# Which partial sum in DRAM the last tiles of a mixture of experts add into, and who reports the sums

**Profiler page.** How to read it: one execution, slowest core, us unless ns; L and a number is a source line. 1 busy time by engine, 2 the same in 40 slices (tenths; PEclk the granted TensorE clock), 3 DMA queues, 4 the chain that set the end, 5 groups by cost and what they waited for, 6 DMA issues and landing times.

```text
span 493.2 us, 8597 instructions
## 1 busy us (share of the span) xinstructions
PE 426.5 (86%) x2082; PEld 315.6 (64%) x2082; DVE 303.7 (62%) x1162; ACT 194.7 (39%) x502; POOL 286.3 (58%) x226
## 2 busy tenths in 40 slices
PE   0937999999999598999999999999999999999600
PEld 0727758757767446777777777777777777777400
DVE  3999899999886586444444444444444444444166
ACT  3631734733641420444444444444444444444300
POOL 3000028778878777777877666666666666666700
PEclk9986999999999589999999999999999999999855
DMA  6999922332569887988777666666666666666599
GB/s 245 385 354 392 404 95 95 126 114 84 173 234 315 310 295 240 269 236 175 132 128 129 118 117 118 116 118 118 118 116 112 118 116 114 115 116 105 67 359 333
DMA packets 59501, 91.56 MB, mean 186 GB/s; under 512 B 6836, under 2 KB 50228, under 8 KB 59188
## 3 DMA queue, kind: packets, MB, share of 16 engines
q1 hardware_dynamic: 35743, 55.07, 33.6%
q0 software_dynamic: 20160, 29.11, 32.2%
q10 hardware_dynamic: 3541, 6.73, 4.0%
HBM read 47.87 MB, written 43.02 MB: 184 GB/s over the span
## 4 chain that ended last, share of the span: by engine, by line
PE 61%; DVE 15%; POOL 9%; DMA 7%; issue 5%; ACT 2%; DVEq 0%; SPq 0%; POOLq 0%
PE bank L1261 25%; PE bank L1280 18%; POOL expert_lists L447 9%; PE bank L1250 5%; PE bank L1271 4%; DVE arena L724 4%; PE bank L1108 2%; DMA arena<-token_sums 2%; DVE arena L702 2%; DMA token_sums<-shd_sb,dest 2%; PE bank L1142 1%; PE bank L1120 1%; DMA payload<-expert_lists 1%; DMA rows<-x 1%; DVE arena L736 1%
## 5 line engine op out<-in xcount | busy, mean ns | idle before, releaser
L447 POOL DMA_INDIRECT expert_lists<-payload,slots x96 | 114.2, 1190 | 94.4 <-DVE slots L829 65.3
L1261 PE MATMUL bank<-wgu,work 128*128 x432 | 145.7, 460 | 1.3 <-DVE work L1035 1.3
L1280 PE MATMUL bank<-wd,work 88*128 x432 | 111.0, 379 | 0.0
L1053 DVE TENSOR_TENSOR work<-work,bank 128x176 f32<-128x176 f32 x108 | 36.4, 337 | 119.2 <-ACT work L599 119.2
L1261 PEld LDWEIGHTS bank<-wgu,work 128*128 128x128 f32 x432 | 73.5, 190 | 24.4 <-issue 1.6
L599 ACT ACTIVATE work<-bank 128x176 f32<-128x176 f32 x108 | 34.2, 317 | 111.4 <-PE bank L1261 111.4
L1280 PEld LDWEIGHTS bank<-wd,work 88*128 88x128 f32 x432 | 73.3, 190 | 6.0 <-issue 0.2
L459 POOL DMA_INDIRECT token_sums<-shgu_sb,dest x35 | 54.5, 1558 | 28.3 <-ACT shgu_sb L614 18.9
L1035 DVE COPY work<-bank 128x256 f32<-128x256 f32 x108 | 45.8, 424 | 25.9 <-PE bank L1250 25.6
L459 POOL DMA_INDIRECT token_sums<-q_sb,dest x28 | 43.6, 1558 | 22.9 <-ACT q_sb L614 17.7
L724 DVE TENSOR_TENSOR arena<-arena,q_sb 128x448 f32<-128x448 f32 (+7 forms) x120 | 45.5, 453 | 0.4 <-ACT arena L510 0.4
(11 more groups left out here) (171 smaller groups left out, 545.0 us busy)
## 6 DMA issues: line engine op xcount, KB each, us to landing
payload<-expert_lists SPq DMA_DIRECT2D x108, 152.0 KB, 2.6
expert_lists<-blank SPq DMA_DIRECT2D x1, 5016.0 KB, 23.4
wgu<-w_gu SPq DMA_DIRECT2D x1, 4928.0 KB, 18.9
wgu<-w_gu SPq DMA_DIRECT2D x7, 704.0 KB
arena<-token_sums SPq DMA_DIRECT2D x9, 512.0 KB, 8.2
wd<-w_down SPq DMA_DIRECT2D x4, 704.0 KB
wd<-w_down ACTq DMA_DIRECT2D x7, 352.0 KB
token_sums<-blank SPq DMA_DIRECT2D x1, 2304.0 KB, 26.5
```

What stands on the lines that cost most here:

```text
L447: nc.gpsimd.indirect_dma_start(lists, bass.IndirectOffsetOnAxis(ap=slots[:, g % 2, b, k:k + 1], axis=0), pay[g % 2][:, b, :], None).then_i ...
L1053: nc.vector.tensor_tensor(win(work, H_AT + t % 2 * M, [[1, M]]), win(work, SG_AT + t % 2 * M, [[1, M]]), bank[2 + t % 2][:, M:2 * M], ALU. ...
L1261: last = nc.tensor.matmul(bank[2 + t % 2][:, 0:2 * M], xT_half(t, k), wgu[:, bass.ds(e * WGU_E + k * 2 * M, 2 * M)], start=(k == 0), stop= ...
L1280: last = nc.tensor.matmul(bank[6 + t % 2][:, 0:L], hT_half(t, c), wd[:, bass.ds(e * WD_E + c * L, L)], start=(c == 0), stop=(c == 1))
```

**Old kernel.**

| | us |
|---|---|
| median of 3 executions | 496.17 |
| lowest, highest | 495.06, 497.85 |
| the profiled execution, its own time | 495.06 |
| its span in the profile | 493.2 |

**Reference program.**

```python
def _L0_ffn_ref(x, w_router, corr_bias, gate_w, up_w, down_w, sh_gate_w, sh_up_w, sh_down_w):
    ...
    combine = jnp.zeros((T, E), dtype=x.dtype).at[jnp.arange(T)[:, None], topk_idx].add(topk_w)
    g = jnp.einsum('th,ehm->etm', xf, gate_w)
    u = jnp.einsum('th,ehm->etm', xf, up_w)
    eo = jnp.einsum('etm,emh->eth', jax.nn.silu(g) * u, down_w)
    routed = jnp.einsum('te,eth->th', combine, eo)
    shared = jax.nn.silu(xf @ sh_gate_w) * (xf @ sh_up_w) @ sh_down_w
    return (routed + shared).reshape(b, s, h)
x = x + jnp.tanh(g_xattn[0]) * _L0_xattn_ref(ctx_2048, ctx_2048, _layernorm(x, axis=-1), L0_xattn_ssm_kernel, L0_xattn_D, 8)
x = x + jnp.tanh(g_ffn[0]) * _L0_ffn_ref(_layernorm(x, axis=-1), ...)
```

**Modification.** From tile 96 on, tiles add into sums 0, 1, 2, 1, and so on; in the last block, 104 adds into sum 0, 105 into sum 1, 106 into sum 2, 107 into sum 1. A tile waits for the latest of the four tiles ahead of it that adds into the same sum. The sums are closed in the order 0, 2, 1. VectorE, after its last tile, waits for the adds of tiles 104 and 106 and reports sums 0 and 2; GpSimd waits for 107 and reports sum 1.

```diff
+LAST_TURN, CLOSING = (0, 1, 2, 1), (0, 2, 1)
...
+        def sum_of(t):
+
+            return t % S if t < 4 * (SURE + 1) else LAST_TURN[t % 4]
+
+        def before_in_sum(t):
+
+            return max((u for u in range(max(0, t - 4), t) if sum_of(u) == sum_of(t)), default=None)
+
+        def last_in_sum(n, i):
+
+            return max(u for u in range(4 * n, 4 * n + 4) if sum_of(u) == i)
...
-            for i in range(S):
-                sp.wait_ge(all_added, i + 1)
+            for k, i in enumerate(CLOSING):
+                if k < S - 1:
+                    sp.wait_ge(all_added, k + 1)
+                else:
+                    sp.wait_ge(all_closed, 1)
...
             def add_tile(t):
                 pool.wait_ge(t_y_copied, t + 1)
                 pool.wait_ge(t_picked, t + 1)
-                if t >= S:
-
-                    pool.wait_ge(t_added[(t - S) % NX], nth(t - S))
+                earlier = before_in_sum(t)
+                if earlier is not None:
+
+                    pool.wait_ge(t_added[earlier % NX], nth(earlier))
...
             def adds_end(n):
-                for i in range(S):
-                    for u in range(4 * n, 4 * n + 4):
-                        if u % S == i:
-                            pool.wait_ge(t_added[u % NX], nth(u))
-                    pool.sem_inc(all_added, 1)
+                u = last_in_sum(n, CLOSING[-1])
+                pool.wait_ge(t_added[u % NX], nth(u))
+                pool.sem_inc(all_closed, 1)
...
-                                        tile_dump[:, t:t + 1], float(t % S * SUM_ROWS), ALU.max, ALU.add)
+                                        tile_dump[:, t:t + 1], float(sum_of(t) * SUM_ROWS), ALU.max, ALU.add)
...
             def steps_end(n):
                 times(n * 4 + 3)
+                dve.wait_ge(t_h, n * 4 + 4)
+                for i in CLOSING[:-1]:
+                    u = last_in_sum(n, i)
+                    dve.wait_ge(t_added[u % NX], nth(u))
+                    dve.sem_inc(all_added, 1)
...
-            for i in range(S - 1):
+            for k, i in enumerate(CLOSING[:-1]):
                 for c, (lo, hi) in enumerate(CHUNKS):
                     dve.wait_ge(sums_in[i][c], 16)
-                    if i:
-                        dve.wait_ge(f_added, (i - 1) * len(CHUNKS) + c + 1)
+                    if k:
+                        dve.wait_ge(f_added, (k - 1) * len(CHUNKS) + c + 1)
```

More of the change, by code:

```diff
@@ L207, in build @@
         t_masked, t_picked = sem("t_masked"), sem("t_picked")
-        all_added = sem("all_added")
+        all_added, all_closed = sem("all_added"), sem("all_closed")
         t_added = [sem(f"tile_added{i}") for i in range(NX)]
@@ L246, in more_blocks @@
                 more_blocks(eng, last, n + 1, ending, next_block)
-        tile_e = win(work, TE_AT, [[1, NTILES]])
         xT_half = lambda t, k: win(work, XT_AT + t % 2 * L + k * P, [[1, P]])
@@ L254, in build @@
         pick_w = lambda t: win(work, TW_AT + t % NPICK, [[1, 1]])
+        def sum_of(t):
[4 more added lines that the diff above has]
+            return max(u for u in range(4 * n, 4 * n + 4) if sum_of(u) == i)
+        tile_e = win(work, TE_AT, [[1, NTILES]])
         def shout_at(b):
@@ L644, in _ @@
                 act.dma_start(out.rearrange("b p l -> p b l")[:, lo:hi, :],
-                              win(arena, ((S - 1) * B + lo) * L, [[L, hi - lo], [1, L]])).then_inc(out_stored, 16)
+                              win(arena, (CLOSING[-1] * B + lo) * L, [[L, hi - lo], [1, L]])).then_inc(out_stored, 16)
         @block.vector
@@ L1080, in _ @@
             for c, (lo, hi) in enumerate(CHUNKS):
-                dve.wait_ge(sums_in[S - 1][c], 16)
+                dve.wait_ge(sums_in[CLOSING[-1]][c], 16)
                 dve.wait_ge(f_added, (S - 2) * len(CHUNKS) + c + 1)
-                end = win(arena, ((S - 1) * B + lo) * L, [[1, (hi - lo) * L]])
+                end = win(arena, (CLOSING[-1] * B + lo) * L, [[1, (hi - lo) * L]])
                 nc.vector.scalar_tensor_tensor(end, end, gates[:, 1:2], rows[:, lo:hi, :].rearrange("p b l -> p (b l)"),
```

**Forecast.** TensorE was taken to bound the kernel up to the last matmul, then loads and VectorE, both nearly full. Of at most 2.5 us, 0.4 to 1 stays; 496.17 less 0.7 gives 495.4 us, range 493.5 to 497.4.

**Outcome.** The edit cost 0.55% of the run time.

| | before | changed |
|---|---|---|
| median of 12 executions each, us | 496.65 | 499.64 |
| lowest, highest, us | 494.76, 499.26 | 496.23, 501.73 |
| the profiled execution, us | 495.06 | 498.27 |
| its span, us | 493.2 | 496.5 |

The ratio is 1.0055, with a 95% interval of 1.003 to 1.008: slower by about 2.7 us. 495.4 us, in 493.5 to 497.4, was forecast.

The account below looks back on a forecast made before the run.

Parts of the forecast that it names:

- VectorE's first piece so comes about 2.5 us earlier, at 469.7: Tail: loads start at 464.8, not 467.31, so VectorE starts the final sums about 2.5 us earlier, the most winnable.
- Tile 106 under the loads: Tail: add of 106, issued at 465.06, lands between 471 and 473; its sum's first piece reaches VectorE near 477.8.
- Tile 107 ... lands at 475.5 to 476: Tail: 107 waits for 105, so lands about 1 us later; the last piece had about that much in hand.
- Of 2.5 us some 0.4 to 1 stays: Tail: of the 2.5 us earlier start 0.4 to 1 us remains as gain, so 0.7 is subtracted from 496.17.
- The strongest way to the other side: Tail: 107 lands 2 to 3 us late, third sum's loads queue behind the second's, adding 1.5 us, to 497.7.
- TensorE's stage: Up to the last matmul: no effect; tiles 2.5 us apart, a 5.0 us old add is met by a 3.8 us landing.

Follow-up runs that it names:

- The turn alone: Changed kernel keeping the new order of tiles and sums, but GpSimd reports all three sums after its last add; 497.39 us, ratio to before 1.0005.

**Why the prediction was wrong.**

Slower by 0.55% (interval 0.3% to 0.8%) was measured where a gain of 0.7 us was forecast. The main cause is that VectorE was made to wait inside the last block's ending: only after that wait, and 4.82 us later, did it reach the code behind the branches that follow, while the loads filled the DMA engines, and its first piece of the final sums began at 477.32 us instead of 472.21.

- **"VectorE's first piece so comes about 2.5 us earlier, at 469.7": this step failed.** The forecast let the first piece start 4.9 us after the first load. The piece was there at 469.8, and the loads began at 464.94 (464.8 forecast). VectorE was not: until 472.33 it waited for tile 106 to report it, and then it took until 477.32 to reach the code of the final sums. The prediction followed data and transfers and took the engine itself for free. It treated the new waits as reports only, but an engine that reports in order also waits in order.
- **What showed the cause.** With VectorE's wait moved behind the branches, all else as changed, the kernel was 0.15% over the one before instead of 0.55%, and the 4.82 us of idle time that nothing in the trace accounts for (the silence) were gone. With ScalarE waiting and reporting in VectorE's place it was 0.21% over. So 0.34 to 0.40 points of the 0.55, 1.7 to 2.0 us, hang on where VectorE waits; the intervals of these ratios reach 0.15 to 0.25 points to either side. The other way round, one added wait for tile 107 in the ending of the kernel before cost 1.09%, with 6.62 us of silence in the trace. The silence is the loading of code, as far as the traces can tell. It is 2.80 us with the loads not yet begun (a marker instruction put behind the branches), 4.82 us and 6.62 us under the loads, and it goes when the wait stands in the code behind. The instruction queue q14 fits it: wherever VectorE leaves without waiting, a transfer of 8 KB starts there 0.7 to 1.0 us after its last tile; where it waits for adds in the ending, that transfer is missing and one comes in the silence, at 475.5 us in the changed kernel. In the five traces that show the first instruction behind the branches waiting for no data, it comes 1.8 us after that transfer starts. The trace does not write the engine's name on the transfer. The Trainium skill, "Runtime: NRT & Kernel Launch", section "Instruction fetch mechanics", says that a taken branch out of the window of loaded instructions forces a DMA fetch before execution can go on; the three silences agree with it.
- **Tile 106 under the loads: right.** Between 471 and 473 was forecast, 472.33 measured; the add took 6.96 us. The sum's first piece could not have been at VectorE before 478. (The steps behind it add up to 488.3 and not 488.2, which changes nothing.)
- **"Tile 107 ... lands at 475.5 to 476": 2 us too early.** It was issued at 470.54, since 105 took 6.2 us under the loads, took 7.4 us itself and landed at 477.9; the third sum's loads were issued at 478.0. In this kernel that was hidden: VectorE came to its last piece about 4 us after it had landed. With VectorE's wait moved behind the branches it was not: there 107 took 7.99 us, and the chain that ended last runs from it over the third sum's loads to VectorE's last pieces. Nor did the last piece have the slack of about 1 us that was put against this: before the change it landed at 487.5 and VectorE began on it at 487.9.
- **"Of 2.5 us some 0.4 to 1 stays": nothing stays.** With ScalarE reporting, VectorE starts 1.2 us earlier than before the change, and the kernel is still 0.21% slower (interval 0.02% to 0.4%). There, the add of tile 106 was issued at about the time of the first load, took 9.1 us, and so kept back the second sum's loads to 474.5; VectorE then idled 3.5 us between pieces. This is read from one trace, and a trace of the kernel before with nothing but the marker added ended VectorE's work at 490.50 as against 490.37 here. The turn alone, with GpSimd reporting as before, cost 0.05% (-0.1% to +0.19%): not told from nothing.
- **"The strongest way to the other side"** was that 107 lands 2 to 3 us late and the third sum's loads stretch the tail by 1.5 us, to 497.7. The late landing came, 3.0 us, but it did not set the end of the changed kernel, and 497.7 is still below the 499.64 measured. It may be part of what is left once VectorE's wait is out of the way: that kernel took 497.65 us. That this is close to 497.7 proves nothing, as the share of 107 in it was not measured.
- **TensorE's stage: right in its outcome, not in its reason.** A wait for the add two tiles back was to be met by a landing of 3.8 us. The add of tile 97 took 4.93 us, and at tiles 99, 101 and 103 GpSimd did wait for adds, up to 0.8 us longer than before. Two tiles' time is 5.0 us, so it caught up by tile 104 (461.13 for 460.94), and the 0.20 us between them were there before the first of these waits.

What stays open is the rest of 0.15 to 0.21%, 0.7 to 1.0 us. The trace with ScalarE reporting points to the adds held up by the earlier loads, the trace with the wait behind the branches to tile 107, late for the same reason and by its turn. No run took the new turn back and kept the early loads, or held back the loads and kept everything else.

**What to carry to other kernels.**

A report costs the engine that makes it its place in the program: whatever stands behind the wait, the loading of its code included, starts only afterwards. So let an engine wait only in front of work that needs the wait, and let it leave a chain of branches while it is idle, early and before the DMA engines are full. In a trace, look for an idle time that ends with "issue" just behind a branch, and compare the instruction queues of the two kernels: a transfer that moved from before the wait to behind it tells more than one that is merely there. And where the last updates and the first reads share the DMA engines, reads that start earlier can hold up the updates that the later reads wait for.

**What the runs showed of the hardware that was not expected.**

- From the last instruction ahead of a chain of branches to the first one behind it VectorE needed 2.80 us with the DMA engines free of the loads. From the end of a wait that ended under the loads it needed 5.0 us, 5.5 us and 6.7 us. Of that, 1.8 us lie behind the start of an 8 KB transfer on an instruction queue in each of these traces; the load lengthened the time until that transfer started, from 1.0 to 3.2, 3.7 and 4.9 us.
- An indirect add of 128 rows of 1 KB mostly landed 3.8 us after its issue in the quiet (4.9 and 5.4 us were seen too), and 4.8 to 9.1 us when loads of 2 MB were issued around it; it took 8.02 us and 9.1 us when it was issued 0.4 us and 0.14 us ahead of the first of them. The Trainium skill, "DMA: Bandwidth & Descriptors", section "Queues, rings and completion order", says that a DMA engine takes turns between the queues that have work, by packets. These two adds agree with that: they took more than twice as long although all the loads were issued after them.
